# A recurrent cell on one Trainium2 core: TensorE's loop of one step, the last 192 gate columns folded into 96, a step's input gates put in one place by GpSimd

## The chip, the cores and the metric

The program runs on one core of a Trainium2 chip. The metric is the device time of one execution in microseconds (us). Five engines work in parallel and meet at semaphores: TensorE (PE; its weight loads are listed as PEld), VectorE (DVE), ScalarE (ACT), GpSimd (POOL) and SyncE (SP), which issues most transfers. A "q" behind an engine's name (PEldq) marks instructions that the engine's sequencer handles alone: branches, register operations, semaphore updates.

## The reference, cut to what matters

The program is a stack of four layers, each a graph network and a dense block, over 625 nodes of 512 features. The change lies in the third dense block alone, a recurrent cell that runs over the 625 rows one after the other. Four cells exist; at each step a small selector takes the one with the highest logit for the current hidden state, cell state and input, and that cell's gates are computed:

```python
def _lstm_activate(gates, c):
    i, f, g, o = jnp.split(gates, 4, axis=-1)
    c_new = jax.nn.sigmoid(f) * c + jax.nn.sigmoid(i) * jnp.tanh(g)
    h_new = jax.nn.sigmoid(o) * jnp.tanh(c_new)
    return (h_new, c_new)

B, T, I, H, S = (64, 128, 512, 512, 4)
W_hh = jax.random.normal(ks[2], (S, 4 * H, H), jnp.float32) * sc_h
W_sel = jax.random.normal(ks[5], (S, 2 * H + I), jnp.float32) * sc_h
```

The products of the inputs with `W_ih` for all rows are made ahead of the loop and lie in a scratch tensor in memory. What stays inside the loop is, for each step, the 2048 products of `W_hh` of the chosen cell with the hidden state, the cell's activations, and the choice.

## The kernel before

`stage_lstm` holds the loop; every engine has its own program in it. The state lies with 128 units on the partitions and 4 chunks (`KC`) beside each other. The weights `whh` lie in SBUF as two fp16 parts (a large one and a rest), so that a step has 8 pairs of part and chunk. The hidden state is the weight that is loaded (4 columns of `hpair`: the large and the small part of h, each beside zeros), and `whh` is what streams. The four gates go to four 32-column quarters of TensorE (`j` in `products`), so four matmuls of one pair of part and chunk run side by side; the text calls such four a quadruple.

A step of TensorE, in the order of its queue:

- nine small matmuls for the selector's logits (L1659, L1662, L1667), which wait for c and tanh(c);
- the first 2 chunks of the products for all four cells, 8 quadruples of 320 columns into `ps_rows` (L1683 to L1685; the trace lists all products under the helper's line, L1674), while VectorE finds the best cell;
- a load of the choice into a register (L1688) and two levels of branches (L1704 to L1713); then, for the chosen cell, 6 more quadruples of 320 columns into `ps_rows` (semaphore `rows_first`), 8 quadruples of 192 columns into `ps_rows_last` (`rows_last`), and 4 matmuls that put the step's input gates from `xgb` into `ps_gates` (L1701);
- after the jump out of the branch, 16 matmuls (`turn`, L1718) that turn the rows of gates into columns and add them in `ps_gates`: 10 of them need ScalarE's copy of the first 320 columns (`evac_a`, L1609), 6 need VectorE's copy of the last 192 (`evac_v`, L1574).

Then ScalarE's tanh (L1593), VectorE's cell update (L1551 to L1562) and ScalarE's tanh of c (L1595) follow, and the next step's products wait for the new h (`hp_ready`). The loop of TensorE (L1655) holds two steps, and its end stands behind the second step's `turn`. SyncE loads the input gates of the next rows into two buffers `xgb`, one for each step of the loop; GpSimd keeps h in `hist` (L1632) and waits for the loads before it copies the selector's input column (L1640).

Of the kernel before, what the change touches and what calls it, by code (L numbers as in the profile page):

```python
# [27 lines left out]
N = 625  # L28
# [1369 lines left out]
GATE_SLOT = (0, 1, 3, 2)  # L1398

# [91 lines left out]
def stage_lstm(nc, whh, xg, xsel, pairs, wsel, ident, gsel, hist):  # L1491
# [9 lines left out]
    FIRST = 5 * 64  # L1501
    assert 1 + LOOPS * UN == N
    with ExitStack() as ctx:
        def sb(name, shape, dt=F32):
# [3 lines left out]
        hpair = sb("h_pair", [128, KC, 6], F16)  # L1508
# [5 lines left out]
        gsb = sb("gate_rows", [128, D])  # L1514
        ok, tc = sb("out_gate", [128, KC]), sb("tanh_c", [128, KC])
        wgated = sb("wsel_out_gate", [128, KC, PAIRS])
        xcol = sb("xsel_now", [128, UN])
# [8 lines left out]
            "gates", "acted", "fi", "tanh_c", "kept", "seen_v", "seen_a", "seen_g", "seen_pe", "xg_used")}  # L1526
        with nc.Block() as block:
            @block.sync
            def _(sp):
                sp.dma_start(xg0[:].rearrange("p (h e) -> p h e", h=2), xg[0, :, :, 0, :].rearrange("h p e -> p h e")).then_inc(S["xg0_in"], 16)  # L1530
                with sp.Fori(0, LOOPS) as i:
                    for g in range(UN):

                        sp.wait_ge(S["xg_used"], i * UN + (g + 1))
                        for h in range(2):
                            sp.dma_start(xgb[:, g, h, :].rearrange("p (s e) -> p s e", s=CELLS), xg[:, h, :, ds(i * UN + (1 + g), 1), :].rearrange("s p t e -> p s (t e)")).then_inc(xg_in[g], 16)

            @block.vector
            def _(v):
# [7 lines left out]
                def cell(k):  # L1547
# [12 lines left out]
                    nc.vector.tensor_tensor(hpair[:, :, 2], ok[:], tc[:], ALU.mult).then_inc(S["h_made"], 1)  # L1560
                    v.wait_ge(S["h_made"], k * 2 + 2)
                    nc.vector.tensor_tensor(hpair[:, :, 3], hcur[:], hpair[:, :, 2], ALU.subtract).then_inc(S["hp_ready"], 1)  # L1562
# [6 lines left out]
                def step(k):  # L1569
# [5 lines left out]
                    cell(k)  # L1575
# [8 lines left out]
                for q in range(UN):  # L1584
                    step(last + q + 1)
                    if q < UN - 1:
                        choose(last + q + 2)
# [36 lines left out]
            def _(g):  # L1624
                nc.gpsimd.tensor_copy(xcol[:], xsel[:, 1:1 + UN]).then_inc(S["kept"], 1)
                g.wait_ge(S["h_made"], 1)
                nc.gpsimd.tensor_copy(hist[:, 0:1, :], hcur[:]).then_inc(S["kept"], 1)
# [6 lines left out]
                with g.Fori(0, LOOPS - 1) as i:  # L1634
                    for q in range(UN):
                        k = i * UN + (q + 1)
                        keep(k)
                        g.wait_ge(xg_in[q], i * 32 + 64)
                        g.sem_inc(S["seen_g"], 1)
                        nc.gpsimd.tensor_copy(xcol[:, q:q + 1], xsel[:, ds(k + UN, 1)]).then_inc(S["kept"], 1)  # L1640
                for q in range(UN):
                    keep((LOOPS - 1) * UN + q + 1)
                    g.sem_inc(S["kept"], 1)

            @block.tensor
            def _(pe):
                pe.wait_ge(S["init"], CELLS + 3)
                pe.wait_ge(S["xg0_in"], 16)
                pe.sem_inc(S["xg_used"], UN)
                for q in range(UN):  # L1650
                    pe.wait_ge(xg_in[q], 32)
                pe.wait_ge(S["kept"], 1)

                nc.tensor.matmul(psc[:, 0:16], ident[:], xg0[:], start=True, stop=True).then_inc(S["gates"], 1)
                with pe.Fori(0, LOOPS) as i:  # L1655
                    for q in range(UN):
                        k = i * UN + (q + 1)

                        nc.tensor.matmul(psl[0:1, 0:PAIRS], xcol[:, q:q + 1], pairs[:], start=True, stop=False, skip_group_check=True)  # L1659
                        pe.wait_ge(S["c_ready"], k)  # L1660
                        for c in range(KC):
                            nc.tensor.matmul(psl[0:1, 0:PAIRS], ccur[:, c:c + 1], wsel[:, KC + c, :], start=False, stop=False, skip_group_check=True)  # L1662
                        pe.wait_ge(S["w_ready"], k)
                        pe.sem_inc(S["seen_pe"], 1)
                        pe.wait_ge(S["tanh_c"], k)
                        for c in range(KC):
                            m = nc.tensor.matmul(psl[0:1, 0:PAIRS], tc[:, c:c + 1], wgated[:, c, :], start=False, stop=(c == KC - 1), skip_group_check=True)  # L1667
                        m.then_inc(S["logits"], 1)

                        def products(e, part, c, out, lo, hi):  # L1670

                            for j in range(4):
                                at = e * CELL_COLS + (part * KC + c) * GATES + j * D
                                m = nc.tensor.matmul(out[32 * j:32 * j + 4, :], hpair[:, c, 2 - 2 * part:6 - 2 * part], whh[:, at + lo:at + hi],  # L1674
                                                     start=(part == 0 and c == 0), stop=(part == 1 and c == KC - 1), skip_group_check=True)
                            return m

                        def first(e, part, c):

                            return products(e, part, c, psg[:, e * BANK:e * BANK + FIRST], 0, FIRST)  # L1680

                        pe.wait_ge(S["hp_ready"], k)
                        for c in range(AHEAD):  # L1683
                            for e in range(CELLS):
                                first(e, 0, c)  # L1685
                        pe.wait_ge(S["best"], k)
                        pe.sem_inc(S["seen_pe"], 1)
                        s = pe.value_load(code[0:1, 0:1])  # L1688

                        def recurrent(e):  # L1690
                            for part in range(2):
                                for c in range(KC):
                                    if (part, c) >= (0, AHEAD):
                                        m = first(e, part, c)
                            m.then_inc(S["rows_first"], 1)
                            for part in range(2):
                                for c in range(KC):
                                    m = products(e, part, c, psb[:, 0:D - FIRST], FIRST, D)
                            m.then_inc(S["rows_last"], 1)
                            for j in range(4):  # L1700
                                m = nc.tensor.matmul(psc[32 * j:32 * j + 32, 0:16], ident[:, 32 * j:32 * j + 32], xgb[:, q, :, e * 8:(e + 1) * 8], start=True, stop=False, skip_group_check=True)  # L1701
                            m.then_inc(S["xg_used"], 1)

                        with pe.If(s < 1 << 16):  # L1704
                            with pe.If(s < 1 << 8):
                                recurrent(3)
                            with pe.Else():
                                recurrent(2)
# [436 lines left out]
```

## Time and profile before

| | us |
|---|---|
| median of 3 runs | 7352.69 (7345.49 to 7358.05) |
| the profiled execution | 7357.06 |
| its span, first to last instruction | 7355.3 |
| outside the span | 1.8 |
| stretch of the recurrent loop in the trace | 3846 to 6919 |

Busy in the whole span: PE 6006.1 us (82%), PEld 3955.6 (54%), DVE 2571.5 (35%), ACT 1700.1 (23%), POOL 892.6 (12%). Matmuls are pipelined and their ends are modelled, so a busy PE is not a PE at its peak. The loop has 624 steps in which the previous state enters.

### The profile page before, as it was taken

What the parts mean: (1) busy time and instruction counts of PE and PEld (TensorE: products, weight loads), DVE (VectorE), ACT (ScalarE), POOL (GpSimd) and SP (SyncE); (2) the same over time, 40 slices, a digit from 0 to 9 for tenths busy, and PEclk for the clock granted to TensorE, in tenths of its full rate; (3) what the DMA queues carried; (4) which work ended last, traced back from release to release, by engine and by line L of the source; (5) the groups of instructions that cost most, each with busy time, mean ns of one, the idle gap of its engine ahead of it and who ended that gap; (6) DMA issues with size and microseconds to landing.
All of it is one profiled execution on the core that took longest, in us unless ns stands there. A gap on an engine that the chain in (4) does not pass through costs nothing. (4 is left out here: it accounts for less than half of the span.)

```text
span 7355.3 us, 485992 instructions
## 1 busy us (share of the span) xinstructions
PE 6006.1 (82%) x209195; PEld 3955.6 (54%) x209195; DVE 2571.5 (35%) x11980; ACT 1700.1 (23%) x8390; POOL 892.6 (12%) x2042
## 2 busy tenths in 40 slices
PE   6857999999999999997888888888888888888731
PEld 5524555555555555554786666666666666666510
DVE  5334444444444221111332222222222222222267
ACT  0122333333333333331001111111111111111111
POOL 0011111111111881000000000000000000000000
PEclk9978999999999999997999999999999999999965
DMA  1011111111111110000221111111111111111100
GB/s 46 0 50 32 33 33 33 34 33 34 33 34 33 43 41 4 0 0 14 109 96 7 7 7 7 7 7 7 7 7 7 7 7 7 7 7 7 20 13 7
DMA packets 753962, 162.33 MB, mean 22 GB/s; under 512 B 700138, under 2 KB 716942, under 8 KB 753893
## 3 DMA queue, kind: packets, MB, share of 16 engines
q1 hardware_dynamic: 702564, 86.79, 7.9%
q0 software_dynamic: 47872, 54.13, 2.6%
q10 hardware_dynamic: 3456, 20.48, 0.7%
q8 instruction: 43, 0.70, 0.0%
q14 instruction: 27, 0.21, 0.0%
HBM read 132.90 MB, written 28.16 MB: 22 GB/s over the span
## 5 line engine op out<-in xcount | busy, mean ns | idle before, releaser
L1674 PE MATMUL ps_rows<-whh,h_pair 128*4 128x320 f16 x34944 | 1304.6, 299 | 87.2 <-issue 3.3
L1073 PE MATMUL ode_busy<-ode_busy_x,ode_busy_w 128*32 128x384 f16 (+2 forms) x17216 | 1110.6, 324 | 22.9 <-issue 14.5
L1674 PEld LDWEIGHTS ps_rows<-whh,h_pair 128*4 128x4 f16 x34944 | 734.5, 84 | 513.7 <-DVE h_pair L1562 156.8
L1574 DVE COPY gate_rows<-ps_rows_last 128x192 f32<-128x192 f32 x624 | 223.0, 357 | 1712.2 <-PE ps_rows_last L1674 1712.2
L1067 PEld LDWEIGHTS ode_psa<-ode_a,ode_w2t 128*32 128x32 f32 x19968 | 420.2, 108 | 708.5 <-ACT ode_a L1176 563.2
L1186 DVE SCALAR_TENSOR_TENSOR ode_part<-ode_b 128x1 f32<-128x1 f32 x624 | 113.8, 182 | 1602.3 <-ACT ode_b L1178 1602.3
L1609 ACT COPY gate_rows<-ps_rows 128x320 f32<-128x320 f32 x624 | 266.0, 426 | 1676.2 <-PE ps_rows L1674 1676.2
L1178 ACT ACTIVATE ode_b<-ode_psa 128x1 f32<-128x1 f32 x2496 | 427.5, 171 | 876.6 <-PE ode_psa L1067 876.6
L1067 PE MATMUL ode_psa<-ode_a,ode_w2t 128*32 128x1 f32 x19968 | 607.2, 180 | 0.9 <-issue 0.5
L1084 PE MATMUL ode_pso<-whh 125*32 125x170 f32 (+3 forms) x9600 | 565.3, 311 | 26.1 <-issue 26.1
L1674 PE MATMUL ps_rows_last<-whh,h_pair 128*4 128x192 f16 x19968 | 522.2, 246 | 0.0
L1718 PE MATMUL ps_gates<-l_gsel,gate_rows 128*32 128x4 f32 x19968 | 398.2, 176 | 147.2 <-DVE gate_rows L1574 146.8
L1662 PE MATMUL ps_logits<-l_wsel,gates_and_c 128*1 128x16 f32 x4992 | 219.7, 176 | 295.0 <-DVE gates_and_c L1554 295.0
L1067 PE MATMUL ode_psa<-ode_ones,ode_b_parts 128*32 128x1 bf16 x9988 | 458.7, 163 | 0.0
L1176 ACT ACTIVATE ode_a<-ode_psu 128x1 f32<-128x1 f32 x1872 | 320.9, 171 | 590.0 <-PE ode_psu L1067 590.0
L1674 PEld LDWEIGHTS ps_rows_last<-whh,h_pair 128*4 128x4 f16 x19968 | 429.6, 85 | 50.1
L1718 PEld LDWEIGHTS ps_gates<-l_gsel,gate_rows 128*32 128x32 f32 x19968 | 298.4, 110 | 202.3 <-DVE gate_rows L1574 201.7
L1632 POOL COPY l_hist<-h_now 128x4 f32 x624 | 116.3, 186 | 2233.1 <-DVE h_pair L1560 2224.8
L1067 PE MATMUL ode_psu<-ode_b,ode_mt_half 128*32 128x1 f32 x9984 | 304.1, 181 | 52.0 <-ACT ode_b L1178 16.2
L1073 PEld LDWEIGHTS ode_busy<-ode_busy_x,ode_busy_w 128*32 128x32 f16 x17216 | 326.6, 95 | 29.8 <-issue 29.3
L1662 PEld LDWEIGHTS ps_logits<-l_wsel,gates_and_c 128*1 128x1 f32 x4992 | 146.9, 81 | 360.0 <-DVE gates_and_c L1554 360.0
L1067 PEld LDWEIGHTS ode_psu<-ode_b,ode_mt_half 128*32 128x32 f32 x9984 | 199.7, 108 | 249.3 <-ACT ode_b L1178 244.5
(494 smaller groups left out, 9719.8 us busy)
## 6 DMA issues: line engine op xcount, KB each, us to landing
xg_buf<-xg_scratch SPq DMA_DIRECT2D x1248, 16.0 KB, 1.9
split_raw<-in_whh_t SPq DMA_DIRECT2D x64, 256.0 KB, 2.6
ig_w<-in_wih_t SPq DMA_DIRECT2D x8, 2048.0 KB, 11.7
xg_scratch<-ig_out ACTq DMA_DIRECT2D x16, 832.0 KB, 3.6
xg_scratch<-ig_out ACTq DMA_DIRECT2D x8, 836.0 KB, 3.4
whh<-h_scratch SPq DMA_DIRECT2D x105, 62.5 KB, 2.1
h_scratch<-mlp_h SPq DMA_DIRECT2D x40, 125.0 KB, 2.3
whh<-up_scratch,whh POOLq DMA_INDIRECT x208, 5.3
```

The lines of the kernel that those rows point to most:

```text
L1067: m = nc.tensor.matmul(ps[32 * j:32 * j + 32, 0:1], w[:, 32 * j:32 * j + 32], col, start=start, stop=stop, skip_group_check=True)
L1073: nc.tensor.matmul(ps_busy[32 * j:32 * j + 32, 0:cols], busy_w[:, 32 * j:32 * j + 32], busy_x[:, 0:cols], start=True, stop=True, skip_grou ...
L1084: m = nc.tensor.matmul(acc[b][lo:hi, lo_col:hi_col], B["hot"][a][:, lo:hi], B["m"][a][:, b * BANK + lo_col:b * BANK + hi_col], start=(a == ...
L1176: nc.scalar.activation(a_col[:], ps_u[:, 0:1], ACT.Tanh).then_inc(S["a"], 1)
L1178: nc.scalar.activation(b_col[r][:, s:s + 1], ps_a[:, 0:1], ACT.Tanh).then_inc(S["b"], 1)
L1186: nc.vector.scalar_tensor_tensor(part[:], b[:, 1:2], 2.0, b[:, 0:1], ALU.mult, ALU.add).then_inc(S["s"], 1)
L1574: nc.vector.tensor_copy(gsb[:, FIRST:D], psb[:, 0:D - FIRST]).then_inc(S["evac_v"], 1)
L1609: nc.scalar.copy(gsb[:, 0:FIRST], psg[:, e * BANK:e * BANK + FIRST]).then_inc(S["evac_a"], 1)
L1632: nc.gpsimd.tensor_copy(hist[:, ds(k, 1), :], hcur[:]).then_inc(S["kept"], 1)
L1662: nc.tensor.matmul(psl[0:1, 0:PAIRS], ccur[:, c:c + 1], wsel[:, KC + c, :], start=False, stop=False, skip_group_check=True)
L1674: m = nc.tensor.matmul(out[32 * j:32 * j + 4, :], hpair[:, c, 2 - 2 * part:6 - 2 * part], whh[:, at + lo:at + hi], start=(part == 0 and c ...
L1718: m = nc.tensor.matmul(psc[32 * j:32 * j + 32, c:16:4], gsb[:, c * 128 + 32 * j:c * 128 + 32 * j + 32], gsel[:], start=False, stop=(c == K ...
```

## The change

All of it is in `stage_lstm` and in the layout of its inputs.

1. The last columns. The units are ordered anew on the host so that of chunks 2 and 3 the last 32 units come first (columns 256 to 319) and the other 96 of each stand behind (columns 320 to 415 and 416 to 511). Each side of 96 goes through TensorE by itself, with 8 columns of h as weights (`hpair` is wider, and the place in it from which the 8 are read is moved by 4 for the second side), so that side 0 lands in rows 0 to 3 of a quarter and side 1 in rows 4 to 7 of the same 96 columns. It is 64 matmuls of 96 columns (L1715) in place of 32 of 192.
2. VectorE copies 96 columns (L1590) in place of 192.
3. The turn: 10 matmuls wait for `evac_a` as before (L1757; the last two of them are both of quarter 3), and 3 matmuls (`turn_pair`, L1761), each of two chunks at once with 8 columns streamed, wait for `evac_v`, in place of 6.
4. TensorE's loop holds one step and is turned round: the first products stand ahead of it, an iteration is `gates_of(k)` and then `products_of(k + 1)`, and the last gates stand behind it. The loop's end so comes between a step's products and its turn.
5. GpSimd copies a step's input gates (128x64) from the load's buffer to one place, `xg_now` (L1645), after TensorE used the last ones (`xg_used`); TensorE reads them there in every step. VectorE waits for that copy (`x_now`) ahead of making h. SyncE loads two rows ahead, after the copy freed the buffer.

```diff
+                def load_gates(g, token):
+                    for h in range(2):
+                        sp.dma_start(xgb[:, g, h, :].rearrange("p (s e) -> p s e", s=CELLS), xg[:, h, :, ds(token, 1), :].rearrange("s p t e -> p s (t e)")).then_inc(xg_in[g], 16)
+                def gates_of_next_turn(i, g):
+                    sp.wait_ge(S["x_now"], i * UN + (g + 1))
+                    load_gates(g, i * UN + (UN + 1 + g))
...
+                    if more:
+                        v.wait_ge(S["x_now"], k + 1)
+                        v.sem_inc(S["seen_v"], 1)
                     v.wait_ge(S["tanh_c"], k + 1)
                     nc.vector.tensor_tensor(hcur[:], ok[:], tc[:], ALU.mult).then_inc(S["h_made"], 1)
...
                     v.wait_ge(S["rows_last"], k)
-                    nc.vector.tensor_copy(gsb[:, FIRST:D], psb[:, 0:D - FIRST]).then_inc(S["evac_v"], 1)
+                    nc.vector.tensor_copy(gsb[:, FIRST:], psb[:, 0:LAST]).then_inc(S["evac_v"], 1)
...
+                def gates_now(buffer, turns):
+                    g.wait_ge(xg_in[buffer], turns * 32 + 32)
+                    g.sem_inc(S["seen_g"], 1)
+                    nc.gpsimd.tensor_copy(xnow[:], xgb[:, buffer]).then_inc(S["x_now"], 1)
...
+                        g.wait_ge(S["xg_used"], k)
+                        g.sem_inc(S["seen_g"], 1)
+                        gates_now(1 - q, i + q)
+                        keep(k)
+                        logits_now(k + 2)
...
-                            for part in range(2):
-                                for c in range(KC):
-                                    m = products(e, part, c, psb[:, 0:D - FIRST], FIRST, D)
-                            m.then_inc(S["rows_last"], 1)
+                    def last(e, side, part, c):
+                        lead = LEAD - 4 * side - 2 * part
+                        for j in range(4):
+                            at = e * CELL_COLS + (part * KC + c) * GATES + j * D + FIRST + side * LAST
+                            m = nc.tensor.matmul(psb[32 * j:32 * j + 8, 0:LAST], hpair[:, c, lead:lead + 8], whh[:, at:at + LAST],
+                                                 start=(side == 0 and part == 0 and c == 0), stop=(side == 1 and part == 1 and c == KC - 1), skip_group_check=True)
+                        return m
...
-                        pe.wait_ge(S["evac_a"], k)
-                        turn(0)
-                        turn(1)
-                        turn(2, (0, 1))
-                        pe.wait_ge(S["evac_v"], k)
-                        turn(2, (2, 3))
-                        turn(3).then_inc(S["gates"], 1)
+                    pe.wait_ge(S["evac_a"], k)
+                    for c in range(2):
+                        for j in range(4):
+                            turn(c, j, c * 128 + j * 32)
+                    for c in range(2, 4):
+                        turn(c, 3, 256 + (c - 2) * 32)
+                    pe.wait_ge(S["evac_v"], k)
+                    for j in range(3):
+                        m = turn_pair(j)
+                    m.then_inc(S["gates"], 1)
+
+                products_of(1)
+                with pe.Fori(1, N - 1) as k:
+                    gates_of(k)
+                    products_of(k + 1)
+                gates_of(N - 1)
```

TensorE's queue before, at the end of the loop (the branch of the last cell of the second step, then the end of the loop; `x24` counts equal matmuls, `4x320` is the result's shape):

```order
L1674 MATMUL ps_rows<-whh,h_pair 4x320 x24
L1674 MATMUL ps_rows_last<-whh,h_pair 4x192 x32
L1701 MATMUL ps_gates<-xg_buf,ident 32x16 x4
L1712 UNCONDITIONAL_BRANCH
L1718 MATMUL ps_gates<-l_gsel,gate_rows 32x4 x16
L1655 REGISTER_ALU
L1655 COMPARE_AND_BRANCH
```

and the same place of the changed kernel, where the row behind the loop's end is the copy of the turn for the last step:

```order
L1706 MATMUL ps_rows<-whh,h_pair 4x320 x24
L1715 MATMUL ps_rows_last<-whh,h_pair 8x96 x64
L1739 MATMUL ps_gates<-xg_now,ident 32x16 x4
L1750 UNCONDITIONAL_BRANCH
L1776 REGISTER_ALU
L1776 COMPARE_AND_BRANCH
L1757 MATMUL ps_gates<-l_gsel,gate_rows 32x4 x10
L1761 MATMUL ps_gates<-l_gsel,gate_rows 32x2x4 x3
```

The loop's end moved from behind the turn to ahead of it, and now comes once a step.

GpSimd's queue before, one iteration (two steps; the `ISA` rows set registers):

```order
L1632 COPY l_hist<-h_now 128x4
L1638 ISA
L1640 ISA
L1640 COPY xsel_now<-l_xsel 128x1
L1631 ISA
L1632 ISA
L1632 COPY l_hist<-h_now 128x4
L1640 ISA
L1640 COPY xsel_now<-l_xsel 128x1
```

and one step of the changed kernel:

```order
L1643 ISA
L1645 COPY xg_now<-xg_buf 128x64
L1649 ISA
L1650 ISA
L1650 COPY l_hist<-h_now 128x4
L1654 REGISTER_ALU
L1656 ISA
L1656 COPY xsel_now<-l_xsel 128x1
```

The copy of 64 columns stands ahead of the two small ones; in the code, the wait for the load goes with it.

## Rows read from the trace of the kernel before

**Rows 1.** Stretch of the loop: us, busy us (x count) of PE PEld DVE ACT POOL, PEclk, DMA share, GB/s.

```profile
3846.00:6919.00 3073.00, 2475.36 (x91091) 1859.29 (x91086) 874.05 (x5614) 508.76 (x1871) 233.14 (x1246) 1.00 0.12 7
```

**Rows 2.** Timeline of one step: start us, us, engine line op out<-in xcount [idle before <-releaser].

```profile
4999.40 0.18 ACT L1593 ACTIVATE gates_and_c<-ps_gates 128x16 f32<-128x16 f32 x1 [0.99 <-PE ps_gates L1718]
...
4999.90 0.23 DVE L1556 TENSOR_TENSOR wsel_out_gate<-l_wsel,out_gate 128x64 f32<-128x64 f32 x1
...
5000.25 0.16 DVE L1559 TENSOR_TENSOR h_now<-out_gate,tanh_c 128x4 f32<-128x4 f32 x1
...
5000.76 2.07 PE L1674 MATMUL ps_rows<-whh,h_pair 128*4 128x320 f16 x56
...
5002.66 0.83 PE L1674 MATMUL ps_rows_last<-whh,h_pair 128*4 128x192 f16 x32
5002.89 0.43 ACT L1609 COPY gate_rows<-ps_rows 128x320 f32<-128x320 f32 x1 [2.66 <-PE ps_rows L1674]
5003.24 0.20 PEld L1701 LDWEIGHTS ps_gates<-xg_buf,ident 128*32 128x32 f32 x8
...
5003.38 0.34 PE L1718 MATMUL ps_gates<-l_gsel,gate_rows 128*32 128x4 f32 x20
5003.55 0.36 DVE L1574 COPY gate_rows<-ps_rows_last 128x192 f32<-128x192 f32 x1 [2.72 <-PE ps_rows_last L1674]
...
5003.96 0.29 PE L1718 MATMUL ps_gates<-l_gsel,gate_rows 128*32 128x4 f32 x12 [0.24 <-DVE gate_rows L1574]
5004.30 0.18 ACT L1593 ACTIVATE gates_and_c<-ps_gates 128x16 f32<-128x16 f32 x1 [0.99 <-PE ps_gates L1718]
5004.44 0.11 PEld L1659 LDWEIGHTS ps_logits<-l_pairs,xsel_now 128*1 128x1 f32 x2 [0.28 <-issue]
```

**Rows 3.** Instructions of L1674 in the loop: count, duration ns min/median/max, first and last start.

```profile
L1674 PE MATMUL ps_rows<-whh,h_pair x34944: 296/299/474, 3846.2 to 6916.7; 128*4 128x320 f16 x200
L1674 PEld LDWEIGHTS ps_rows_last<-whh,h_pair x19968: 85/85/129, 3851.3 to 6917.3; 128*4 128x4 f16 x200
L1674 PE MATMUL ps_rows_last<-whh,h_pair x19968: 246/246/368, 3851.5 to 6917.4; 128*4 128x192 f16 x200
```

**Rows 4.** Timeline, PE and PEld: products not yet ended at 5003.02.

```profile
5002.82 0.67 PE L1674 MATMUL ps_rows_last<-whh,h_pair 128*4 128x192 f16 x24
5002.99 0.26 PEld L1674 LDWEIGHTS ps_rows_last<-whh,h_pair 128*4 128x4 f16 x12
```

**Rows 5.** TensorE's sequencer at L1687, L1710 and L1655 in this step, columns as in rows 3.

```profile
L1687 PEldq EVENT_SEMAPHORE  x1: 51/51/51, 5000.9 to 5000.9; - x1
L1710 PEldq COMPARE_BRANCH  x1: 169/169/169, 5003.0 to 5003.0; - x1
L1655 PEldq ALU_OP  x1: 36/36/36, 5004.0 to 5004.0; - x1
L1655 PEldq COMPARE_BRANCH  x1: 208/208/208, 5004.1 to 5004.1; - x1
L1655 PEldq MOVE  x1: 37/37/37, 5004.4 to 5004.4; - x1
```

**Rows 6.** Timeline, PEld and PE: this step's products begun up to 5000.92.

```profile
5000.76 0.23 PEld L1674 LDWEIGHTS ps_rows<-whh,h_pair 128*4 128x4 f16 x12 [0.25 <-DVE h_pair L1562]
5000.76 0.44 PE L1674 MATMUL ps_rows<-whh,h_pair 128*4 128x320 f16 x8
```

**Rows 7.** VectorE by line and shape in the loop: busy us, mean ns, idle before.

```profile
L1574 DVE COPY gate_rows<-ps_rows_last 128x192 f32<-128x192 f32 x624 | 223.0, 357 | 1712.2 <-PE ps_rows_last L1674 1712.2
L1567 DVE TENSOR_REDUCE best_hits<-ps_logits 1x4 uint8<-1x16 f32 x624 | 101.5, 163 | 0.0
```

**Rows 8.** GpSimd by line and shape in the whole span, columns as in rows 7.

```profile
L1632 POOL COPY l_hist<-h_now 128x4 f32 x622 | 115.9, 186 | 2224.8 <-DVE h_pair L1560 2224.8
L1329 POOL CAST whh<-split_big 128x512 f32 x64 | 39.1, 610 | 15.8 <-POOL split_big L1326 15.8
```

**Rows 9.** The page's list of transfers: issues, KB each, us from issue to landing.

```profile
xg_buf<-xg_scratch SPq DMA_DIRECT2D x1248, 16.0 KB, 1.9
```

More of the change, by code:

```diff
@@ L1398 @@
 GATE_SLOT = (0, 1, 3, 2)
+FIRST_COLS = 320
 def stage_input_gates(nc, xt, wih_in, bias_a_in, bias_b_in, xg):
@@ L1500, in stage_lstm @@
     AHEAD = 2
-    FIRST = 5 * 64
+    FIRST, LAST = FIRST_COLS, (D - FIRST_COLS) // 2
+    LEAD = 6
     assert 1 + LOOPS * UN == N
@@ L1545, in _, with cell @@
                 v.wait_ge(S["init"], CELLS + 3)
-                def cell(k):
+                def cell(k, more=True):
                     v.wait_ge(S["acted"], k + 1)
@@ L1567, in choose, with step @@
                     nc.vector.tensor_reduce(hits[:], psl[0:1, 0:PAIRS].rearrange("p (e o) -> p e o", e=CELLS), X_AXIS, ALU.min).then_inc(S["best"], 1)
-                def step(k):
+                def step(k, more=True):
                     v.wait_ge(S["kept"], k * 2)
@@ L1573, in step @@
                     v.wait_ge(S["rows_last"], k)
-                    nc.vector.tensor_copy(gsb[:, FIRST:D], psb[:, 0:D - FIRST]).then_inc(S["evac_v"], 1)
-                    cell(k)
+                    nc.vector.tensor_copy(gsb[:, FIRST:], psb[:, 0:LAST]).then_inc(S["evac_v"], 1)
+                    cell(k, more)
                 cell(0)
@@ L1584, in _ @@
                 for q in range(UN):
-                    step(last + q + 1)
+                    step(last + q + 1, q < UN - 1)
                     if q < UN - 1:
@@ L1648, in _ @@
                 pe.wait_ge(S["xg0_in"], 16)
[L1649 to L1652, printed above, removed]
+                pe.wait_ge(S["x_now"], 1)
+                pe.wait_ge(S["x_col"], 1)
                 nc.tensor.matmul(psc[:, 0:16], ident[:], xg0[:], start=True, stop=True).then_inc(S["gates"], 1)
[L1655 to L1660, printed above, removed]
-                        for c in range(KC):
[L1662 to L1690, printed above, removed]
@@ L1700, in recurrent @@
[L1700 to L1708, printed above, removed]
@@ L1709, in _ @@
-                        with pe.Else():
-                            with pe.If(s < 1 << 24):
-                                recurrent(1)
-                            with pe.Else():
-                                recurrent(0)
-                        def turn(c, quarters=range(4)):
-                            for j in quarters:
-                                m = nc.tensor.matmul(psc[32 * j:32 * j + 32, c:16:4], gsb[:, c * 128 + 32 * j:c * 128 + 32 * j + 32], gsel[:], start=False, stop=(c == KC - 1), skip_group_check=True)
-                            return m
@@ L1721, in _ @@
-                        pe.wait_ge(S["evac_a"], k)
-                        turn(0)
-                        turn(1)
-                        turn(2, (0, 1))
-                        pe.wait_ge(S["evac_v"], k)
-                        turn(2, (2, 3))
-                        turn(3).then_inc(S["gates"], 1)
+                                    m = last(e, side, part, c)
+                        m.then_inc(S["rows_last"], 1)
+                        for j in range(4):
+                            m = nc.tensor.matmul(psc[32 * j:32 * j + 32, 0:16], ident[:, 32 * j:32 * j + 32], xnow[:, :, e * 8:(e + 1) * 8], start=True, stop=False, skip_group_check=True)
@@ new lines, in recurrent, with gates_of, turn, turn_pair @@
+                        m.then_inc(S["xg_used"], 1)
+                    with pe.If(s < 1 << 16):
+                        with pe.If(s < 1 << 8):
+                            recurrent(3)
+                        with pe.Else():
+                            recurrent(2)
+                    with pe.Else():
+                        with pe.If(s < 1 << 24):
+                            recurrent(1)
+                        with pe.Else():
+                            recurrent(0)
+                def gates_of(k):
+                    def turn(c, j, at):
+                        nc.tensor.matmul(psc[32 * j:32 * j + 32, c:16:4], gsb[:, at:at + 32], gsel[:, 0:4], start=False, stop=(c >= 2), skip_group_check=True)
+                    def turn_pair(j):
+                        return nc.tensor.matmul(psc[32 * j:32 * j + 32, 0:16].rearrange("p (s c) -> p c s", c=KC)[:, 2:4, :], gsb[:, FIRST + 32 * j:FIRST + 32 * j + 32], gsel[:, 4:12],
+                                                start=False, stop=True, skip_group_check=True)
+                    pe.wait_ge(S["evac_a"], k)
+                    for c in range(2):
+                        for j in range(4):
+                            turn(c, j, c * 128 + j * 32)
[5 more added lines that the diff above has]
+                    m.then_inc(S["gates"], 1)
```

91 lines of the change are left out of this document (63 added, 28 removed).

## The prediction

> **What bounds the kernel now.** I read first the busy times by stretch, then the timeline of one step, then the lines and shapes inside it. The loop takes 3073 us of the span at a granted clock of 1.00, the 2.4 GHz level [rows 1], so 4.92 us for each of 624 steps. The timeline shows one step of 4.90 us, from ScalarE's tanh at 4999.40 to the next at 5004.30 [rows 2], and no two long pieces of it overlap: each engine waits for another. Times below are us from that tanh. The new h is split and the products begin at 1.36; the last columns begin at 3.26; VectorE copies them from 4.15 to 4.51; the last 6 turns begin at 4.56 and the tanh at 4.90. So whatever lies on this chain counts 624 times, and one hundredth of a us in it is 6 us of the kernel. Work beside it is free until it is late: ScalarE's copy (done at 3.92), the first 10 turns (4.32), and TensorE's loop end, which stands behind the turns. It shows as an idle 0.28 us ahead of the logits' first load at 5.04 [rows 2], while TensorE waits for the cell's update anyway.
>
> **Last columns: 64 matmuls for 32.** The four of a quadruple run side by side. 14 quadruples of 320 columns begin within 2.07 less 0.299 less 0.01 us, so 135.5 ns apart; 8 of 192 within 0.83 less 0.246 less 0.01, so 82 ns apart [rows 2, 3]. A line through both is 0.42 ns a column and 2 ns. A quadruple of 96 should take 42.5 ns: 16 of them 0.68 us, where 8 took 0.66. Cost +0.02. Bounds: 40 ns (columns alone), or 85 ns, if a quadruple is not shorter than a weight load lasts [rows 3]; I take the line, since the turns follow each other on one quarter every 33 ns ((0.34 less 0.173)/5 [rows 2]). The last matmul begins at 3.91 and lasts 0.206 (0.246 less 96 columns), so ends at 4.11; VectorE starts 0.05 behind it, as before.
>
> **VectorE's copy.** 192 columns take 357 ns, 16 columns from the same kind of memory 163 [rows 7]: 1.1 ns a column, so 251 ns for 96. It ends at 4.41 and TensorE could go on at 4.46, where it went on at 4.56. Gain 0.10.
>
> **The turn.** 6 turns are 12 passes in four rounds; from the first begin to the last 0.12 us, the first interval 0.055 and the others 0.033. Three turns of one round and a repeat need 0.07. Gain 0.05. If nothing else were late, the tanh would come at 4.46 + 0.07 + 0.17 + 0.05 = 4.75, a gain of 0.15.
>
> **TensorE's loop end.** This is what I expect to be late. Before, the only thing between the products and the turns is the jump out of the branch, 0.17 us from 5003.0 on [rows 5], that is at 3.62: 0.22 ahead of the first load of L1701 [rows 2], and hidden. The sequencer is there so early because it runs ahead of the engine, and the rows say how far. From the oldest matmul that has not ended at 5003.02, the first of the third quadruple of 192, there stand 6 quadruples with their loads (48 instructions) [rows 4] and the 16 of L1701: 64. Counted by what had not begun, it is 12 + 8 + 16 = 36. A second place speaks for the first count: at 5000.9 the sequencer is past all 64 instructions of the first products [rows 5], none of the matmuls has ended, and only 12 loads and 8 matmuls have begun [rows 6], so 44 wait unbegun.
>
> The Trainium skill (TensorE: Matmul & The Clock Gate, opening table) gives TensorE a queue of 64; the trace agrees with 64 not ended. By that the sum below is +0.12, by 36 not begun it is +0.04.
>
> With 64 not ended, the last of L1739 enters when the tenth of sixteen short quadruples has ended. Before it was the second of eight (3.26 + 0.08 + 0.01 + 0.246 = 3.60, jump at 3.62). Now 3.26 + 9 x 0.0425 + 0.01 + 0.206 = 3.86, jump at 3.88, because 64 short matmuls reach less far ahead in time. Behind it comes the loop's end, in every step and ahead of the turn: jump 0.17, a gap of 0.06, then from the register addition to the first load behind the backward branch 0.43 (36, 208 and 37 ns and the gaps between [rows 5], to the load at 5004.44 [rows 2]). The first turn begins at 4.54, not at 3.96, and VectorE's copy is ready at 4.46 before it. All 13 turns are then in the way: quarter 3 has 4 of them, 8 passes, 0.02 + 0.055 + 6 x 0.033 = 0.27 from the first load to its last begin, then 0.17 and 0.05 to the tanh. The tanh comes at 5.03: +0.12 to +0.13 a step. By the smaller count the jump comes at 3.80 and the tanh at 4.94, +0.04; if quarter 3's last passes also hold back the pairs, 5.08, +0.18.
>
> **GpSimd, SyncE, VectorE's new wait.** The copy to one place is bounded by 186 ns (4 columns) and 610 ns (512) [rows 8]; 0.24 on the line between. It starts when L1739 is done (about 4.2) and is wanted when h is made in the next step, 5.8 in this count: over a us of cover. If the cover were gone it would cost its 0.24 and the load's rest. The load it waits for is issued two steps ahead, 9.8 us, and lands 1.9 us after issue [rows 9]. GpSimd's queue behind the copy (h to `hist`, the selector's column) waits for h anyway. VectorE's semaphore update stands between L1556, which ends at 0.73, and L1559, which starts at 0.85 [rows 2]; the 0.12 cover it. All cost 0.
>
> **Sum.** 623 iterations x 0.12 = +75 us against the profiled execution's 7357 us (7355.3 of span), which is 4 above the median. From the median: **7428 us**.
>
> **Rivals.**
> *The loop end is covered.* Its price would be nothing if the jump came by 3.6: TensorE idles between its last products and VectorE's copy, from about 4.0 to 4.46, and the 0.66 from jump to turn must end there. Then the tanh is at 4.75 to 4.80 and the kernel 60 to 90 us faster, about 7275. It decides at a jump at 3.76 (the step as long as before). For it: the gap is there. Against it: by both counts the jump is later. The Trainium skill (Advanced Engine Details and Errata, Control Flow Timing) puts a jump at about 51 ns and a compare-and-branch at about 108; the trace has 169 and 208, and its rows decide. With the page's two figures the first turn would begin at 4.32, the tanh come at 4.81 and the kernel end at about 7297.
> *Nothing to see.* The jump between 3.74 and 3.78, +/-0.02 a step: within 15 us of before.
> *Short quadruples do not get shorter than a load.* 16 x 85 ns in place of 0.66: +0.70 a step, +437 us, 7790. Loads of 85 ns stand in rows 3, but loads of the turns last as long and follow at 33 ns. The Trainium skill (TensorE: Matmul & The Clock Gate, Wait — 56ns, not 53.3ns?) has a floor of about 25 ns from one matmul's start to the next; the trace disagrees for four quarters side by side, 82/4 = 20.5 ns. By that floor 64 would take 1.6 us and the kernel about 7940.
>
> **How the numbers follow.** Forecast, slower by 0.04 to 0.2 a step (7378 to 7480): 0.76. Slower by more, the third rival among it: 0.04. Nothing to see: 0.06. Covered: 0.14. A measurement here tells 0.2% (15 us) from no change, so faster 0.14, same 0.06, slower 0.80. The range reaches from the edge of the second rival, 7355, to 7490 (the forecast's bound and a little for quadruples of 44 ns); it leaves out the covered case, 0.14, and the 0.04 above.
>
> **What would show it.** In the changed kernel's timeline the 64 matmuls of 96 columns should take 0.85 us from the first start to the last end, VectorE's copy 0.25, the first turn begin about 0.08 us behind where VectorE's copy lets it, with an idle ahead of it put down to issue and not to ScalarE or VectorE, and TensorE's jump stand some 0.05 ahead of L1739's matmuls. The idle of 0.28 ahead of the logits should be gone. I am wrong if the turns' wait ends on VectorE's copy with 10 turns done before it (the first rival), if the short quadruples are not 42 ns apart, or if h waits for GpSimd.

## The result, and the profile after

| | us |
|---|---|
| before, median of 8 runs | 7355.01 (7345.49 to 7358.05) |
| changed kernel, median of 8 runs | 7716.71 (7704.25 to 7733.16) |
| ratio | 1.0493, 95% interval 1.0482 to 1.0505 |
| span of its profiled execution | 7714.4 |

The change makes the kernel 4.9% slower. The forecast was 7428, so the direction was right, but the loss is 362 us, nearly five times the 75 forecast, and outside the range.

The stretch of the recurrent loop in the changed kernel, whole and then two pieces of it; columns as in [rows 1]:

```profile
3846.00:7281.00 3435.00, 2654.18 (x107310) 1940.39 (x107310) 812.67 (x5617) 509.54 (x1872) 380.68 (x1871) 0.92 0.10 6
5110.00:5230.00 120.00, 90.97 (x3980) 68.32 (x3984) 30.99 (x215) 19.18 (x71) 14.27 (x71) 0.99 0.11 6
5240.00:5305.00 65.00, 53.74 (x1656) 36.45 (x1660) 11.80 (x82) 7.77 (x28) 5.72 (x29) 0.74 0.08 5
```

The loop takes 3435 us where it took 3073 [rows 1], and that is the whole loss. The granted clock is what differs at first sight: 0.92 over the loop, where it was 1.00. The two pieces show that 0.92 is a mean of two things. From 5110 to 5230 the clock is at 0.99, and one of its steps is a long one; from 5240 to 5305 it is at 0.74, so that in part of each step there TensorE runs at 1.2 GHz and not at 2.4.

The timeline of one step outside such a piece, columns as in [rows 2]:

```profile
4999.89 0.18 ACT L1609 ACTIVATE gates_and_c<-ps_gates 128x16 f32<-128x16 f32 x1 [1.18 <-PE ps_gates L1761]
...
5001.26 2.07 PE L1706 MATMUL ps_rows<-whh,h_pair 128*4 128x320 f16 x56
...
5003.16 0.85 PE L1715 MATMUL ps_rows_last<-whh,h_pair 128*8 128x96 f16 x64
5003.39 0.43 ACT L1625 COPY gate_rows<-ps_rows 128x320 f32<-128x320 f32 x1 [2.67 <-PE ps_rows L1706]
...
5004.07 0.26 DVE L1590 COPY gate_rows<-ps_rows_last 128x96 f32<-128x96 f32 x1 [2.75 <-PE ps_rows_last L1715]
5004.46 0.29 PEld L1757 LDWEIGHTS ps_gates<-l_gsel,gate_rows 128*32 128x32 f32 x18 [0.49 <-issue]
5004.46 0.24 POOL L1645 COPY xg_now<-xg_buf 128x64 f32<-128x64 f32 x1 [2.90 <-PE ps_gates L1739]
...
5004.73 0.17 PE L1757 MATMUL ps_gates<-l_gsel,gate_rows 128*32 128x4 f32 x1
...
5004.99 0.18 ACT L1609 ACTIVATE gates_and_c<-ps_gates 128x16 f32<-128x16 f32 x1 [1.18 <-PE ps_gates L1761]
```

This step lasts 5.10 us; the one in [rows 2] lasts 4.90. VectorE's copy ends at 5004.33, but the turn begins with its first load at 5004.46, after an idle 0.49 put down to issue. That is the loop's end, late, as forecast. TensorE's sequencer in this step, the jump out of the branch and the loop's backward branch, columns as in [rows 3]:

```profile
L1745 PEldq COMPARE_BRANCH  x1: 169/169/169, 5003.8 to 5003.8; - x1
L1776 PEldq COMPARE_BRANCH  x1: 207/207/207, 5004.1 to 5004.1; - x1
```

And a step inside the second piece, same columns:

```profile
5252.21 0.18 ACT L1609 ACTIVATE gates_and_c<-ps_gates 128x16 f32<-128x16 f32 x1 [1.18 <-PE ps_gates L1761]
...
5253.58 3.74 PE L1706 MATMUL ps_rows<-whh,h_pair 128*4 128x320 f16 x56
...
5257.09 0.91 PE L1715 MATMUL ps_rows_last<-whh,h_pair 128*8 128x96 f16 x64
...
5258.06 0.26 DVE L1590 COPY gate_rows<-ps_rows_last 128x96 f32<-128x96 f32 x1 [4.42 <-PE ps_rows_last L1715]
5258.45 0.29 PEld L1757 LDWEIGHTS ps_gates<-l_gsel,gate_rows 128*32 128x32 f32 x18 [0.49 <-issue]
...
5258.98 0.18 ACT L1609 ACTIVATE gates_and_c<-ps_gates 128x16 f32<-128x16 f32 x1 [1.19 <-PE ps_gates L1761]
```

It lasts 6.77 us. The same 56 matmuls of 320 columns take 3.74 us and not 2.07: all of the difference is in them, and the rest of the step, from 5257.09 on, takes as long as in the other within 0.06. The granted clock of that step, first in its products up to the last columns, then from there to the next step's products, columns as in [rows 1]:

```profile
5253.58:5257.09 3.51, 3.51 (x56) 1.99 (x60) 0.06 (x1) 0.00 (x0) 0.19 (x1) 0.53 0.08 5
5257.09:5260.35 3.26, 2.02 (x122) 1.69 (x115) 1.25 (x9) 0.82 (x3) 0.42 (x2) 0.98 0.09 5
```

So the lower level falls on the products, behind the pause; from the last columns on, through the next pause, the clock is at 0.98. By the starts of L1609 in the trace, 150 of 624 steps are over 6 us (median 6.76), 134 of them in runs of 5 to 11 steps, with some 20 to 40 steps between the runs that take 5.10 but for one. In the trace of before only the first two steps are that long.

So the 362 us split in two. The usual step went from 4.901 to 5.097 us (medians over the loop): 624 x 0.196 = **122 us**. The mean step of the changed kernel lies 0.408 above its median, which is 254 us in all; that of before lies 0.025 above its own, 15 us. The difference is 239 us. The 148 long steps behind the first two lie 242 us above the median, and these are the lower level; the first two, which also wait for issue, are 15 us over it (8 in the kernel before). So **the 239 us are the clock**, but for a few.

### The profile page after: what moved, and what is told of

The parts are those of the page before. It is cut to its first block and busy times, and to the rows that moved or that the text cites. A ratio compares the mean times of both kernels' runs of the same rounds, so it can differ in the third digit from the quotient of the medians.

```text
span 7714.4 us, 522790 instructions
## 1 busy us (share of the span) xinstructions
PE 6187.7 (80%) x225419; PEld 4039.7 (52%) x225419; DVE 2508.4 (33%) x11980; ACT 1700.7 (22%) x8390; POOL 1040.3 (13%) x2667
## 5 line engine op out<-in xcount | busy, mean ns | idle before, releaser
L1706 PE MATMUL ps_rows<-whh,h_pair 128*4 128x320 f16 x34944 | 1514.6, 332 | 98.7 <-issue 10.1
L1706 PEld LDWEIGHTS ps_rows<-whh,h_pair 128*4 128x4 f16 x34944 | 818.0, 91 | 614.6 <-DVE h_pair L1578 161.4
L1590 DVE COPY gate_rows<-ps_rows_last 128x96 f32<-128x96 f32 x624 | 160.9, 258 | 1977.2 <-PE ps_rows_last L1715 1977.2
L1715 PEld LDWEIGHTS ps_rows_last<-whh,h_pair 128*8 128x8 f16 x39936 | 537.8, 91 | 72.6
L1715 PE MATMUL ps_rows_last<-whh,h_pair 128*8 128x96 f16 x39936 | 571.1, 213 | 0.0
L1757 PE MATMUL ps_gates<-l_gsel,gate_rows 128*32 128x4 f32 x12480 | 271.7, 176 | 246.0 <-issue 245.5
L1645 POOL COPY xg_now<-xg_buf 128x64 f32<-128x64 f32 x624 | 147.7, 237 | 2071.2 <-PE ps_gates L1739 2067.8
L1757 PEld LDWEIGHTS ps_gates<-l_gsel,gate_rows 128*32 128x32 f32 x12480 | 223.1, 111 | 300.7 <-issue 300.7
L1067 PE MATMUL ode_psu<-ode_b,ode_mt_half 128*32 128x1 f32 x9984 | 304.5, 181 | 51.7 <-ACT ode_b L1178 16.4
```

Of the source, the lines that this page charges most:

```text
L1067: m = nc.tensor.matmul(ps[32 * j:32 * j + 32, 0:1], w[:, 32 * j:32 * j + 32], col, start=start, stop=stop, skip_group_check=True)
L1590: nc.vector.tensor_copy(gsb[:, FIRST:], psb[:, 0:LAST]).then_inc(S["evac_v"], 1)
L1645: nc.gpsimd.tensor_copy(xnow[:], xgb[:, buffer]).then_inc(S["x_now"], 1)
L1706: m = nc.tensor.matmul(psg[32 * j:32 * j + 4, e * BANK:e * BANK + FIRST], hpair[:, c, LEAD - 2 * part:LEAD - 2 * part + 4], whh[:, at:at + ...
L1715: m = nc.tensor.matmul(psb[32 * j:32 * j + 8, 0:LAST], hpair[:, c, lead:lead + 8], whh[:, at:at + LAST], start=(side == 0 and part == 0 an ...
L1757: nc.tensor.matmul(psc[32 * j:32 * j + 32, c:16:4], gsb[:, at:at + 32], gsel[:, 0:4], start=False, stop=(c >= 2), skip_group_check=True)
```

## The experiments

The theory to be tested had two parts: the loop's end ahead of the turn makes the step longer, because the short matmuls no longer cover it; and the pause between a step's products and the next step's, longer by that, makes the clock fall. The rivals were the fold itself, the loop itself, GpSimd's copy, and some cause of the clock's fall other than that pause. Of each edit the main lines are shown. All times are medians of 3 rounds against the kernel before (7357.5 for the first four, 7358.6 for the last three).

**Only the loop's end moved back behind the turn** (from the changed kernel):

```diff
-                products_of(1)
-                with pe.Fori(1, N - 1) as k:
+                with pe.Fori(1, N) as k:
+                    products_of(k)
                     gates_of(k)
-                    products_of(k + 1)
-                gates_of(N - 1)
```

> The changed kernel with one edit: TensorE's loop of one step is not turned round, an iteration is products_of(k) and then gates_of(k), so that the loop's end stands behind the turn again. In the trace of the changed kernel most steps take 5.10 us and 150 of 624 take about 6.76 at the lower clock level. Theory (the loop's end ahead of the turn lengthens the step, and the longer pause between products lets the clock fall): the first turn follows ScalarE's copy again at about 3.97 us behind the tanh instead of 4.57, the next tanh comes at 4.75 to 4.80, the granted clock of the loop is 1.00, and the time is 7265 to 7300 us. Rival (the 64 short matmuls with 8 columns of weights make the clock fall): the step is shorter, but 100 or more steps still run at the lower level, and the time stays above 7400 us.

Measured 7278.02 us, ratio 0.9892 (0.9876 to 0.9909). Its loop, and the turn in one step:

```profile
3846.00:6840.00 2994.00, 2594.18 (x107276) 1969.87 (x107280) 811.34 (x5608) 509.15 (x1870) 380.22 (x1869) 1.00 0.12 7
```

```profile
5002.90 0.26 DVE L1590 COPY gate_rows<-ps_rows_last 128x96 f32<-128x96 f32 x1 [2.75 <-PE ps_rows_last L1715]
5003.22 0.15 PEld L1761 LDWEIGHTS ps_gates<-l_gsel,gate_rows 128*32 128x32 f32 x6
...
5003.52 0.18 ACT L1609 ACTIVATE gates_and_c<-ps_gates 128x16 f32<-128x16 f32 x1 [0.86 <-PE ps_gates L1761]
...
5003.78 0.12 PEld L1691 LDWEIGHTS ps_logits<-l_pairs,xsel_now 128*1 128x1 f32 x2 [0.41 <-issue]
```

With the loop's end behind the turn the idle put down to issue (0.41) stands ahead of the selector's logits, while TensorE would wait for the cell's update anyway. The last three turns begin 0.06 us behind VectorE's copy, the step is 4.783 us, the clock stays at 1.00. Against the 4.901 of before, the fold is worth 0.118 us a step; only the place of the loop's end turned it into a loss. This version beats both kernels.

**Only the fold undone** (the changed kernel with 32 matmuls of 192 columns and 16 turns, the loop still turned round, GpSimd's copy kept):

```diff
-                        for side in range(2):
-                            for part in range(2):
-                                for c in range(KC):
-                                    m = last(e, side, part, c)
+                        for part in range(2):
+                            for c in range(KC):
+                                m = last(e, part, c)
```

> The loop turned round and GpSimd's copy of the input gates kept, the fold undone: 8 quadruples of 192 columns, VectorE's copy of 192 columns, 10 and 6 turns. Theory (the jump is taken when no more than 64 instructions ahead of it have not ended, and 64 reach back further in time when the matmuls are long): jump at 3.62 us behind the tanh, first turn at about 4.29, 10 turns done at about 4.65, VectorE's copy ready at 4.56, tanh at 4.90 to 4.95; clock 1.00; 7350 to 7385 us. Rival (the end of the loop ahead of the turn costs the same whatever the products are): tanh at 5.1 or later, 7470 us and more, with steps at the lower level. GpSimd's copy and the new wait cost nothing by both.

Measured 7355.71 us, ratio 0.9998 (0.9989 to 1.0008), clock 1.00 in the loop. Timeline of one step:

```profile
5001.34 0.36 DVE L1590 COPY gate_rows<-ps_rows_last 128x192 f32<-128x192 f32 x1 [2.73 <-PE ps_rows_last L1714]
5001.49 0.44 PEld L1756 LDWEIGHTS ps_gates<-l_gsel,gate_rows 128*32 128x32 f32 x30 [0.25 <-issue]
5001.50 0.51 PE L1756 MATMUL ps_gates<-l_gsel,gate_rows 128*32 128x4 f32 x30 [0.17 <-issue]
5001.73 0.24 POOL L1645 COPY xg_now<-xg_buf 128x64 f32<-128x64 f32 x1 [2.88 <-PE ps_gates L1737]
```

The loop's end stands ahead of the turn here too, but the turn begins at 5001.49, before VectorE's copy is done at 5001.70, so that it costs nothing. The jump out of the branch is at 3.63 us from the tanh (median), where the changed kernel has it at 3.89. The loop alone, and with it GpSimd's copy, SyncE's later loads and VectorE's new wait, cost nothing measurable.

**Only the fold** (the kernel before, its loop of two steps kept):

```diff
-                            for part in range(2):
-                                for c in range(KC):
-                                    m = products(e, part, c, psb[:, 0:D - FIRST], FIRST, D)
+                            for side in range(2):
+                                for part in range(2):
+                                    for c in range(KC):
+                                        m = last(e, side, part, c)
```

> The kernel before with the fold alone: 64 matmuls of 96 columns, VectorE's copy of 96, 10 turns and 3 pairs; TensorE's loop holds two steps with its end behind the second turn, and the input gates lie in two buffers as before. Theory: tanh at 4.75 to 4.80, clock 1.00, 7265 to 7300 us, as in the run with the loop's end behind the turn. Rival (the longer code of two steps, about a third more TensorE instructions in the loop, is not there in time behind the branches): stalls put down to issue among the products, and 7350 us or more.

Measured 13034.71 us, ratio 1.7694 (1.7661 to 1.7727). The instruction queue in the page's list of DMA queues, then the loop, then TensorE in one step of some 14 us:

```profile
q8 instruction: 2835, 46.45, 1.7%
```

```profile
3846.00:12590.00 8744.00, 4067.45 (x107208) 2828.39 (x107208) 843.12 (x5615) 508.52 (x1871) 232.71 (x1246) 0.58 0.07 8
```

```profile
8004.83 0.34 PE L1727 MATMUL ps_gates<-l_gsel,gate_rows 128*32 128x4 f32 x17 [0.16 <-issue]
...
8008.14 0.21 PE L1659 MATMUL ps_logits<-l_pairs,xsel_now 128*1 128x16 f32 x2 [2.87 <-issue]
...
8012.00 0.57 PE L1674 MATMUL ps_rows<-whh,h_pair 128*4 128x320 f16 x9 [1.03 <-issue]
...
8014.78 1.23 PE L1674 MATMUL ps_rows<-whh,h_pair 128*4 128x320 f16 x15 [2.21 <-issue]
```

46.45 MB of instructions were loaded in place of the 0.74 MB of the changed kernel's page: (46.45 - 0.74) / 312 iterations is 147 KB in each pass through the loop. The rival came out, far beyond the 7350 us that it named as its least. TensorE's idle at the loop's end (2.87 us) and among the products (1.03 and 2.21) is put down to issue; with the row of the queue, it is read as waiting for its own code. The clock is part of the price: it is at 0.58 in the loop. The Trainium skill (Runtime: NRT & Kernel Launch, Instruction fetch mechanics) says that TensorE's code comes in blocks of 16 KiB and that a taken branch to a block that isn't there stalls; the row agrees with the block, 46.45 MB / 2835 = 16.4 KB. So the loop of one step is not an ornament of the change: with the fold's longer code the loop of two steps pays for loading it.

**The pause filled** (the changed kernel with 20 more matmuls of 320 columns in each step behind the turn; their result is used by nothing):

```diff
                     nc.tensor.matmul(psl[0:1, 0:PAIRS], xcol[:], pairs[:], start=True, stop=False, skip_group_check=True)
+                    for c in range(FILL):
+                        for j in range(4):
+                            nc.tensor.matmul(psf[32 * j:32 * j + 4, 0:FIRST], whh[:, 0:4], whh[:, j * D:j * D + FIRST], start=True, stop=True, skip_group_check=True)
                     pe.wait_ge(S["c_ready"], k)
```

> The changed kernel with 20 extra matmuls of 320 columns a step (5 quadruples, about 0.68 us, into a bank that nobody reads) behind the turn, where TensorE waits for the tanh and the cell update; nothing waits for them. Theory (the clock falls because the pause between a step's products and the next became longer): the clock stays at 1.00, every step takes 5.10 us, and the time is 7355 + 624 x 0.196 = 7477 us, within 20. Rival (the clock falls for what the products are, not for the pause): 150 slow steps stay, 7700 us and more.

Measured 7613.76 us, ratio 1.0350 (1.0333 to 1.0367). Loop, and the turn in one step:

```profile
3846.00:7175.00 3329.00, 2951.92 (x119592) 2138.05 (x119596) 811.90 (x5607) 509.27 (x1869) 379.82 (x1868) 1.00 0.11 6
```

```profile
5002.02 0.50 PEld L1761 LDWEIGHTS ps_gates<-l_gsel,gate_rows 128*32 128x32 f32 x18 [0.54 <-issue]
5002.04 0.54 PE L1761 MATMUL ps_gates<-l_gsel,gate_rows 128*32 128x4 f32 x17 [0.45 <-issue]
```

The clock is back at 1.00 and the runs of long steps are gone: with more work, the kernel is 103 us faster. But it is 137 us over the number expected, because the usual step is 5.344 us. The row shows where (L1761 is here the line that was L1757): 17 passes of the turn, 0.34 us in the changed kernel's step, take 0.54. In the trace there is a gap of 0.18 us behind the third matmul of the turn, soon behind the loop's backward branch.

**Less filler** (`FILL` 3 in place of 5):

> The changed kernel with 12 matmuls of 320 columns (3 quadruples, not 5 as in the run with 20) into a spare bank behind the turn in each step; their results are not used. With 20 the clock stayed at 1.00 in the loop and no burst of long steps was left, but the step was 5.34 us and not 5.10: behind the loop's backward branch the turn itself had a gap of 0.18 us between its third and fourth matmul, put down to issue. Theory (that gap comes from where the code lies behind the branch, not from the filled pause; the filler only holds the clock): with less filler the code lies elsewhere, the clock stays at 1.00, and the step is 5.10 to 5.15 us, 7477 to 7510 us, if the gap goes; 7610 if it stays. Rival (the fillers themselves delay the turn of the next step): the step is longer than 5.10 by 3/5 of 0.25, 7570 us. If 12 do not hold the clock, bursts are back and the time is above 7600.

Measured 7492.05 us, ratio 1.0181 (1.0164 to 1.0198); the step is 5.126 us, no run of long steps:

```profile
3846.00:7060.00 3214.00, 2693.18 (x114818) 1927.01 (x114818) 813.17 (x5623) 510.17 (x1874) 382.75 (x1871) 1.00 0.11 6
```

```profile
5002.97 0.34 PE L1761 MATMUL ps_gates<-l_gsel,gate_rows 128*32 128x4 f32 x17 [0.40 <-issue]
```

The 17 passes of the turn take 0.34 us again: the gap is gone with 8 matmuls fewer, so that it doesn't grow in proportion to the filler, as the rival had it. That it was the place of the code wasn't shown, and a limit between 12 and 20 matmuls isn't excluded. With 12 more matmuls the changed kernel is 225 us faster, close to the 239 that were put down to the clock.

**The pause alone made longer** (the kernel before, with one more tanh on ScalarE ahead of that of the gates):

```diff
                     a.wait_ge(S["gates"], k + 1)
+                    nc.scalar.activation(spare[:], wsel[:, 0:8, :].rearrange("p c o -> p (c o)"), ACT.Tanh)
                     nc.scalar.activation(act[:, 0:16], psc[:, 0:16], ACT.Tanh).then_inc(S["acted"], 1)
```

> The kernel before, with one added tanh of 128x128 on ScalarE ahead of the tanh of the gates, in each step. Nothing of TensorE's work, its queue or its loop is touched; only the chain between a step's last columns and the next step's products gets longer, by an estimated 0.17 to 0.27 us (the tanh of 128x16 lasts 184 ns and the copy of 128x320 426 ns in the trace of before, so 128 columns about 270 ns, some of it beside the next instruction). Theory (a longer pause of TensorE alone makes the granted clock fall, as it did in the changed kernel where the pause is 2.34 us in place of 2.17): some of the steps run at the 1.2 GHz level, the stretch of the loop shows less than 1.00, and the time is over 7550 us. Rival (the clock fell in the changed kernel by something else, its short matmuls or its loop end; a longer pause costs only itself): clock 1.00 in the loop, all steps alike, 624 x 0.17 to 0.27 = +106 to +168 us, 7460 to 7525 us.

Measured 7670.40 us, ratio 1.0435 (1.0417 to 1.0452). A stretch between two runs of long steps, and one inside:

```profile
5560.00:5800.00 240.00, 185.85 (x6886) 139.92 (x6878) 65.92 (x423) 47.54 (x188) 17.55 (x94) 1.00 0.11 6
5810.00:5910.00 100.00, 82.77 (x2186) 56.84 (x2178) 21.02 (x135) 15.18 (x60) 5.41 (x29) 0.76 0.09 5
```

TensorE's code, its matmuls and its loop are those of before; only the chain is 0.20 us longer (usual step 5.100). Yet 102 steps are over 6 us, 96 of them in six runs of 16, and the clock falls to 0.76 in them. The rival would have had 7460 to 7525. A longer pause, with neither the short matmuls nor the moved loop's end, is enough.

**The pause made a little shorter** (the changed kernel, the 4 matmuls of the input gates ahead of the last columns):

```diff
                         m.then_inc(S["rows_first"], 1)
+                        for j in range(4):
+                            m = nc.tensor.matmul(psc[32 * j:32 * j + 32, 0:16], ident[:, 32 * j:32 * j + 32], xnow[:, :, e * 8:(e + 1) * 8], start=True, stop=False, skip_group_check=True)
+                        m.then_inc(S["xg_used"], 1)
                         for side in range(2):
...
                         m.then_inc(S["rows_last"], 1)
-                        for j in range(4):
-                            m = nc.tensor.matmul(psc[32 * j:32 * j + 32, 0:16], ident[:, 32 * j:32 * j + 32], xnow[:, :, e * 8:(e + 1) * 8], start=True, stop=False, skip_group_check=True)
-                        m.then_inc(S["xg_used"], 1)
```

> The changed kernel, with the 4 matmuls that bring the input gates put ahead of the last columns in each branch, so that the jump out of the branch, and with it the loop's end, waits for other instructions: with 64 not yet ended the jump would stand behind the end of the eighth of the sixteen short quadruples and not the tenth, 0.05 to 0.08 us earlier. Theory: the loop's end is on the path to the turn, so that the step is 0.05 to 0.08 us shorter, about 5.03 us; and fewer steps than 150 are at the lower clock level, since the pause of TensorE is shorter by the same: 7430 (none of them) to 7660 us. Rival (what the loop end waits for is not what stands in the queue ahead of it): step and time as the changed kernel, 7717 us.

Measured 7452.97 us, ratio 1.0129 (1.0112 to 1.0145):

```profile
3846.00:7029.00 3183.00, 2421.36 (x107343) 1801.35 (x107344) 815.17 (x5625) 509.10 (x1874) 382.94 (x1872) 1.00 0.11 6
```

The step is 5.067 us, 0.030 shorter, and behind the first three steps not one long step is left. Of the 264 us gained, 624 x 0.030 = 19 are the step, and the other 245 the clock. The jump moved from 3.888 to 3.858 us, half of what was expected: the expectation left out that the last columns now begin 0.057 later. With that, the eighth short quadruple ends at 3.326 + 7 x 0.0425 + 0.216 = 3.84, 0.02 ahead of the jump, as the tenth does in the changed kernel. The loop's end waits for what stands in the queue ahead of it. The pause got shorter by more than the step, 2.26 us for 2.34, because the last columns also end later.

The runs beside each other; the pause is from the end of a step's last columns to the begin of the next step's products, by medians over the loop:

| kernel | usual step | pause | steps over 6 us | time |
|---|---|---|---|---|
| before | 4.901 | 2.17 | 2 | 7355 |
| loop end behind the turn | 4.783 | 2.03 | 2 | 7278 |
| loop alone | 4.908 | 2.18 | 2 | 7356 |
| input gates first | 5.067 | 2.26 | 3 | 7453 |
| changed kernel | 5.097 | 2.34 | 150 | 7717 |
| before, one more tanh | 5.100 | 2.37 | 102 | 7670 |
| changed, 12 more matmuls | 5.126 | filled | 3 | 7492 |
| changed, 20 more matmuls | 5.344 | filled | 3 | 7614 |

The two kernels with runs of long steps both have a usual step of 5.10 us, so by themselves they don't tell a long pause from a step of just that length. The two filled ones have longer steps and keep the clock, and the fold alone, with steps of 14.0 us and idle stretches of 1 to 3 us among its matmuls, is at 0.58. So a longer step alone doesn't lower the clock, and at two very different lengths of step it is lower where TensorE has more time with little to do.

## Why the prediction was wrong

**The step that failed is the first one:** "The loop takes 3073 us of the span at a granted clock of 1.00, the 2.4 GHz level". The clock was read as a fact of the kernel and then kept through every later number, without a word that a step with a longer pause might not keep it. It was no term of the sum, no bound and no rival, and everything slower than 0.2 us a step was left a chance of 0.04. What the runs showed in its place: with the pause at 2.34 us in place of 2.17, 150 of 624 steps ran their products largely at the 1.2 GHz level. It is some 239 of the 362 us, and it alone put the time outside the range: without it the kernel would be at about 7717 - 239 = 7478, within 7355 to 7490. The kernel with the input gates first lands near there, at 7453. The price could have been bounded from the rows: [rows 3] has L1674 at 299 ns in the middle and 474 at most, and the first two steps of that trace, 3846 to 3863, stand at a granted clock of 0.63, so a lower level did occur; 14 quadruples at half the clock would take up to 14 x 0.1355 = 1.9 us more in a step; 1.67 was measured.

**The loop's end** was late in the way worked out, but was undersized. Us from the tanh:

| | predicted | measured (median) |
|---|---|---|
| products begin | 1.36 | 1.366 |
| last columns begin | 3.26 | 3.269 |
| jump out of the branch | 3.88 | 3.888 |
| VectorE's copy done | 4.41 | 4.432 |
| first turn's load | 4.54 | 4.564 |
| last turn begins | 4.81 | 4.838 |
| next tanh | 5.03 | 5.097 |

The term was +0.12 a step and measured 0.196. Three hundredths were gathered on the way to the first turn and kept to its last begin. The other four stand at the end: from the last turn's begin to the tanh 0.22 had been counted, and it was 0.26. In the step shown the last matmul ends at 5004.90 and the tanh begins at 5004.99; in [rows 2] it is 5004.25 and 5004.30. Why that is 0.09 and not 0.05 stays open. The count of 64 not yet ended held (jump at 3.888); the smaller count would have had it at 3.80.

**The last columns:** 64 matmuls took 0.85 us from first start to last end, as stated; 42.5 ns a quadruple held, and with it fell the rival of quadruples no shorter than a load. So did the 7940 worked out from the floor in the Trainium skill (TensorE: Matmul & The Clock Gate, Wait — 56ns, not 53.3ns?): with four side by side, matmuls begin 42.5 / 4 = 10.6 ns apart. **VectorE's copy** took 258 ns (251 predicted), **GpSimd's copy** 237 (240), and nothing waited for it. The "all cost 0" of GpSimd, SyncE and VectorE's wait is shown by the loop alone, 0.9998.

**The rival "the loop end is covered"** named the right time for the wrong kernel: 7275 was forecast for it, and 7278 is what comes out once the loop's end is put where it is covered.

## What to carry to other kernels

When a change makes matmuls shorter, ask what their length was hiding: the same number of queued instructions reaches less far ahead in time, and a branch or a loop's end that was free comes onto the path. When a change lengthens the time in which TensorE has little to do, put the clock into the sum as a term of its own: read what the engine's busy stretch would cost at the lower level, and name it as a rival. And where a mended kernel is wanted, look first for another place for the overhead (here behind the turn, 439 us faster) before giving up the idea that brought it.

## What the runs showed of the hardware that was not expected

- The clock fell in 5 to 11 (or 16) steps in a row, each time for the products that follow the pause, and then stayed up by itself, in the changed kernel for 20 steps and more but for one of them. 0.030 us of step (5.067 to 5.097) went with 245 us of the kernel. The Trainium skill (TensorE: Matmul & The Clock Gate, HAM oscillation — how this bites in real kernels) describes a kernel whose matmuls begin at half the clock after each wait for transfers between groups of them. The trace agrees in kind, with small matmuls and not a wait alone in the pause: the products after the pause take 3.74 us in place of 2.07, and later in the same step the last columns take 0.91 against 0.85; but most steps with the same pause keep the clock. What sets the begin of a run of long steps was not tested.
- More work made the changed kernel faster: 12 matmuls a step whose result nobody uses, 225 us.
- A loop that loads 147 KB of code anew in each pass of two steps took 14.0 us a step, 2.9 times that of before, with the clock at 0.58.
- A gap of 0.18 us in the turn, right behind a backward branch, came with 20 more matmuls in the loop and not with 12; its cause was not shown.
